# Opening of a two-pass expert kernel: zero products, GpSimd blocks, and another order of the weight chain

## What was changed

On TensorE two more products on zeros stand at the start (8, not 6), three follow every turned chunk, and eight stand between the weight chain and the wait for the expert tables. The 16 matmuls of the inverse come together ahead of the remainder of expert 6, where half stood ahead of expert 3 and half ahead of expert 4. Twelve of the sixteen blocks (4 to 15) are normalised by GpSimd and not by ScalarE, and stored in the order 1, 2, 3, 0. ScalarE loads the table for Exp ahead of the weight chain and takes the exponentials between its first two weight copies. At the start of both expert loops the first hidden products stand ahead of the third turned tile, and the first GELU ahead of the third copy.

```diff
@@ sync @@
-            for c in (0, 2, 1, 3):
+            for c in (1, 2, 3, 0):
                 sp.wait_ge(xn_ready[c], 1)
@@ gpsimd @@
+            for t in range(4, NB):
+                if t in (4, 8):
+                    pool.wait_ge(scale_ready, t // 8 + 1)
+                last = nc.gpsimd.tensor_scalar(xn[:, t, 1:D], x[:, t, 1:D], rstd[0][:, t:t + 1], shift[0][:, t:t + 1], ALU.mult, ALU.add)
+                if t % 4 == 3:
+                    last.then_inc(xn_ready[t // 4], 1)
@@ scalar, experts (TensorE's experts is changed alike) @@
-                for i in range(3):
-                    turned_high(n0 + i)
-                for i in range(2):
-                    gelu(n0 + i)
+                turned_high(n0)
+                turned_high(n0 + 1)
+                gelu(n0)
+                turned_high(n0 + 2)
+                gelu(n0 + 1)
@@ scalar, opening @@
-            sc.wait_ge(pool_set, 1)
...
-            first_rows(4)
-            first_rows(5)
-            first_rows(6)
-            first_rows(7).then_inc(xn_ready[1], 1)
+            nc.scalar.activation(spare[:, 8:9], eps[:], ACT.Exp)
             w1_hi(0)
+            probability(0, 0, NB, ld0)
             w1_hi(1)
             for e in range(EXPERTS):
                 w1_lo(e)
-                if e < 4:
-                    first_rows(8 + 2 * e)
-                    last = first_rows(9 + 2 * e)
-                    if e % 2:
-                        last.then_inc(xn_ready[2 + e // 2], 1)
                 if e + 2 < EXPERTS:
                     w1_hi(e + 2)
-            probability(0, 0, NB, ld0)
             nc.scalar.activation(spare[:, 1:2], eps[:], ACT.Gelu)
@@ tensor @@
-            keep_busy(6)
+            keep_busy(8)
...
                 raw_turn(c, 4 * c, 6 + c % 2)
+                keep_busy(3)
...
             for e in range(EXPERTS):
-                if e == 3:
-                    inverse(0)
-                if e == 4:
-                    inverse(NB // 2).then_inc(inverse_ready, 1)
+                if e == EXPERTS - 2:
+                    inverse().then_inc(inverse_ready, 1)
                 w1_remainder(e)
                 if e + 2 < EXPERTS:
                     w1_basis(e + 2)
+            keep_busy(8)
             pe.wait_ge(tables_ready, 1)
```

More of the change, by code:

```diff
@@ L120, in program @@
         warm = sb("warm", [P, HIDDEN], F16)
-        spare = sb("spare", [P, 8])
+        spare = sb("spare", [P, 9])
         iota16, negid16 = ch[:, H_IOTA:H_IOTA + P], ch[:, H_NEGID:H_NEGID + P]
@@ L586, in _ @@
             deviations(1)
-            sc.wait_ge(pool_set, 1)
-            def first_rows(t):
-                return normalize(t // 8, 0, (t,), lambda t: xn[:, t, 1:D])
-            first_rows(4)
-            first_rows(5)
-            first_rows(6)
-            first_rows(7).then_inc(xn_ready[1], 1)
+            nc.scalar.activation(spare[:, 8:9], eps[:], ACT.Exp)
             w1_hi(0)
+            probability(0, 0, NB, ld0)
             w1_hi(1)
@@ L1174, in experts @@
                 n0 = f * NT
[L1175 to L1178, removed]
+                turn(n0)
+                turn(n0 + 1)
+                hidden(n0)
+                turn(n0 + 2)
+                hidden(n0 + 1)
                 for i in range(NT):
@@ L1346, in _, with inverse @@
             logits(12, 4, 12).then_inc(logits_ready, 1)
-            def inverse(t0):
-                for t in range(t0, t0 + NB // 2):
+            def inverse():
+                for t in range(NB):
                     pe.wait_ge(inrow_ready, t + 1)
```

## The computation

```python
x = L0_attn_hidden_states                                   # 8 x 256 x 128
x = x + 0.5 * ffn(layernorm(x), Wr, br, W1, b1, W2, b2)
x = x + attn(layernorm(x), Wq, Wk, Wv, Wg, Wo, lepe_w, lepe_b)
x = x + 0.5 * ffn(layernorm(x), Wr, br, W1, b1, W2, b2)

def ffn(x, Wr, br, W1, b1, W2, b2):
    p = softmax(x @ Wr + br)
    h = gelu(einsum('bsd,edh->bseh', x, W1) + b1, approximate=False)
    y = einsum('bseh,ehd->bsed', h, W2) + b2
    return y[argmax(p)] * max(p)                            # of each token
```

## The kernel as it stood

| | |
|---|---|
| median of 3 runs | 233.25 us (232.73 to 237.4) |
| profiled execution, own time | 230.02 us |
| its span | 227.9 us |
| TensorE busy | 192.5 us (84%) |
| VectorE busy | 121.0 us (53%) |
| ScalarE busy | 109.6 us (48%) |
| GpSimd busy | 94.8 us (42%) |
| PE share of the chain that ended last | 50% |
| DMA share of it | 15% |

### Its profile

One profiled execution on the slowest core, in us unless ns is written; L12 is line 12 of the kernel. 1 busy time (PEld: TensorE's weight loads), 2 busy tenths in 40 slices (PEclk: granted clock), 3 DMA queues, 4 the chain that ended last, 5 costly groups with the idle time before them and its releaser, 6 DMA issues.

```text
span 227.9 us, 4740 instructions
## 1 busy us (share of the span) xinstructions
PE 192.5 (84%) x1544; PEld 148.8 (65%) x1544; DVE 121.0 (53%) x460; ACT 109.6 (48%) x271; POOL 94.8 (42%) x116
## 2 busy tenths in 40 slices
PE   7999692997999998799998997777687999999910
PEld 3973231896899997565766873655276989798800
DVE  1945941533142337978998849788577454111000
ACT  3445558444445476532323475464543545455400
POOL 4000027776343075471000000766162877777870
PEclk9999979799999999999999999955779999999985
DMA  7993314479557353114999910212532354432120
GB/s 178 366 390 119 92 49 150 139 245 352 189 155 240 131 174 83 47 46 161 387 380 380 367 39 0 91 50 86 214 85 47 50 72 51 70 50 37 15 16 3
DMA packets 26863, 33.02 MB, mean 145 GB/s; under 512 B 3512, under 2 KB 17976, under 8 KB 26840
## 3 DMA queue, kind: packets, MB, share of 16 engines
q1 hardware_dynamic: 18192, 26.05, 33.0%
q0 software_dynamic: 5072, 4.68, 11.5%
q10 hardware_dynamic: 3576, 2.00, 3.3%
HBM read 11.13 MB, written 15.23 MB: 116 GB/s over the span
## 4 chain that ended last, share of the span: by engine, by line
PE 50%; DMA 15%; DVE 13%; issue 6%; POOL 5%; ACT 5%; SPq 2%; POOLq 1%; DVEq 1%
PE bank L1169 12%; PE bank L1107 4%; DMA ringX<-rows 4%; DMA ring<-table 3%; PE bank L1127 3%; POOL w1f L396 3%; PE bank L1156 3%; DMA out<-ybuf,ringX 3%; PE bank L1157 3%; PE bank L1158 3%; PE bank L1102 2%; PE bank L1233 2%; PE bank L1235 2%; PE bank L1234 2%; POOL out L422 2%
## 5 line engine op out<-in xcount | busy, mean ns | idle before, releaser
L1169 PE MATMUL bank<-ring,act 128*128 128x128 f32 x304 | 44.0, 288 | 0.0
L422 POOL DMA_INDIRECT out<-ybuf,ringX x23 | 36.2, 1574 | 15.5 <-ACT ybuf L490 7.8
L389 POOL DMA_INDIRECT ringX<-rows,idx x23 | 22.8, 990 | 41.8 <-DMA rows<-xn 28.6
L861 DVE TENSOR_TENSOR xl<-bank,xh 128x128 f16<-128x128 f32 x46 | 13.2, 290 | 47.7 <-ACT xh L462 47.6
L1169 PEld LDWEIGHTS bank<-ring,act 128*128 128x128 f32 x304 | 36.8, 191 | 2.5
L415 POOL DMA_INDIRECT rows<-pay,pos x16 | 15.9, 992 | 50.4 <-DVE pos L793 39.3
L468 ACT ACTIVATE act<-bank 128x512 f32<-128x512 f32 x46 | 27.5, 597 | 17.1 <-PE bank L1158 14.1
L1156 PE MATMUL bank<-xh,ring 128*128 128x128 f16 x152 | 29.8, 230 | 3.6 <-DMA ring<-table 1.9
L1157 PE MATMUL bank<-xl,ring 128*128 128x128 f16 x152 | 29.8, 231 | 0.0
L1158 PE MATMUL bank<-xh,ring 128*128 128x128 f16 x152 | 29.7, 230 | 0.0
L462 ACT CAST xh<-bank 128x128 f16<-128x128 f32 x46 | 12.1, 264 | 31.7 <-PE bank L1144 31.7
(11 more groups left out here) (226 smaller groups left out, 404.2 us busy)
## 6 DMA issues: line engine op xcount, KB each, us to landing
rows<-padrow SPq DMA_DIRECT2D x4, 2080.0 KB, 16.1
ring<-table SPq DMA_DIRECT2D x13, 512.0 KB, 4.2
w1f<-w_in SPq DMA_DIRECT2D x4, 512.0 KB, 7.8
table<-w_in SPq DMA_DIRECT2D x4, 512.0 KB, 10.9
ringX<-rows SPq DMA_DIRECT2D x23, 65.0 KB, 1.9
sorted_y<-ybuf ACTq DMA_DIRECT2D x7, 192.0 KB, 3.2
x<-x_in SPq DMA_DIRECT2D x4, 256.0 KB, 5.4
rows<-xn SPq DMA_DIRECT2D x4, 256.0 KB, 2.3
```

Of the source, the lines that this page charges most:

```text
L389: nc.gpsimd.indirect_dma_start(out=ringX[:, n % RX, 0:D], out_offset=None, in_=rows0, in_offset=bass.IndirectOffsetOnAxis(ap=idx[:, n:n + ...
L422: nc.gpsimd.indirect_dma_start(out=out, out_offset=bass.IndirectOffsetOnAxis(ap=ringX[:, n % RX, D:D + 1].bitcast(U32), axis=0), in_=ybuf[ ...
L1169: last = nc.tensor.matmul(o, act[:, n % RING, c * P:(c + 1) * P], weights_of(n)[1][:, c * P:(c + 1) * P], start=False, stop=(c == HC - 1))
```

## Measured

Faster: a run takes 2.8% less time than it did.

The changed kernel takes 222.08 us, median of four runs (221.99 to 225.24), against 233.95 us for the kernel before, median of four (232.73 to 237.4). The ratio of the comparison is 0.9715, 95% interval 0.965 to 0.9781: faster by 2.9%, with an interval that reaches from 2.2 to 3.5%. The two medians alone would say 5.1%; the ratio is taken over the runs in the faster of two states into which executions fall, the medians over all of them, so the ratio is the number to go by. The profiled executions took 230.02 and 222.03 us, with spans of 227.9 and 220.1 us.

What follows compares the result with a forecast made beforehand. One opening chain, logits through gathers to the first expert tile, bounds up to about 40 us; first hidden products move from 39.79 to near 30.5, less one to two us for clock: 233.25 - 8 = 225.3 us, range 222 to 230.

Steps and rivals of the forecast that it cites:

- the one to two us taken off for a falling clock: Expert loop behind the opening: one to two us of the gain deducted because the clock falls while TensorE waits for rows.
- the zeros raise the clock: TensorE's opening: zero products hold the higher clock, logits and turned chunks halve, 10.3 us of work becoming about 5.
- the 2.6 us forecast: TensorE's opening: the twelve products on zeros cost about 2.6 us at full speed.
- the position chain follows by 4 us: Positions behind the ranks: ranks start near 15.7 us, from 19.81, and the position chain moves 4 us.
- gathers start near 26 us: Gathers: GpSimd's twelve blocks, about 0.4 us each, finish before 18 us, ending the store wait until 32.85; start near 26.
- ScalarE's relief brings the weights early: Expert weight branch: ScalarE drops the twelve blocks and converts weights unbroken until about 27 us.
- the branch: Side branch of the opening preparing expert weights, said to end near the main chain, at about 40 us.
- the first hidden product starts near 30.5 us: Start of the expert loop: first hidden products, 39.79 us before, would start near 30.5.

## Afterwards

### Why the prediction was right, and where its steps missed

The forecast was 225.3 us, 222 to 230, from 233.25; measured were 222.08 us and, in another set of runs, 225.89 us, with a ratio of 0.9715 (0.965 to 0.9781). The main cause is a pair. The zero products bring TensorE to its higher clock before the logits, and the sixteen index matmuls (the inverse), moved behind most of the weight chain, keep that chain from stopping. Together they bring the first hidden product of the expert loop from 39.79 to about 32 us. Neither does it alone: with only the zeros added to the kernel before it started at 38.33, with only the inverse moved at 37.66, with the whole change but its zeros in the opening at 36.10, and with the whole change but GpSimd's blocks, their order of stores and the moved Exp at 31.44. The new order of the first tiles and the eight zero products behind the weight chain were in the last of these too, and were never run alone, so their share of the joint gain is open.

That the sum came out near is in part luck: the loop started 1.8 us later than forecast, and the one to two us taken off for a falling clock weren't lost in the profiled execution.

- **That the zeros raise the clock.** Right. Sixteen logit records went from 3.21 to 1.70 us, the ranks from 19.81 to 16.05 (forecast 15.7), and with the zeros taken out of the changed kernel the ranks were at 20.26. The twelve behind the turned chunks cost 0.65 us for three, the 2.6 us forecast. That TensorE ran the whole opening at the lower speed was too wide: in the kernel before, basis pairs took 1.02 us from 20.48 on, and 1.91 again at 29.96.
- **That the position chain follows by 4 us.** Nearly: the index list came at 26.58 and not 30.14, 3.56 us.
- **That gathers start near 26 us, because GpSimd's blocks end the wait for the stored rows.** They started at 27.06, and waited for the index list and not for the stored rows, as forecast. But GpSimd's blocks weren't what ended that wait. With the inverse moved in the kernel before and nothing else changed, and again with ScalarE normalising the twelve blocks in the changed kernel, the first gather waited for the index list too (30.97 and 26.32 us). In the kernel before, ScalarE's last blocks stood behind weight copies that TensorE's stop held up (one waited 2.33 us, until 28.30). GpSimd took 6.30 us for twelve blocks, 0.53 each and not 0.4 (the 640-element product of 1.54 us, scaled by its elements, gives 0.31), and was done at 17.24, before the 18 forecast.
- **That ScalarE's relief brings the weights early.** The time was right (27.37 us, forecast 27), the cause was not. With ScalarE again normalising twelve blocks and loading both tables at the end, the weights were done at 26.87 us and the first hidden product came no later. Before, TensorE's stop of 1.89 us for the row selectors of the inverse, and basis matmuls of 1.91 us at the lower clock behind it, made them late. Moving the inverse alone brought them from 35.90 to 31.52. The prediction priced the branch as ScalarE's; it was TensorE's.
- **That the first hidden product starts near 30.5 us.** It started at 32.32, the largest miss. The second gathered tile was turned 3.63 us after its gather was issued (28.53 to 32.16), against 2.53 before (34.31 to 36.84). A load of expert weights is issued 0.95 to 0.96 us after the last weight half is done, so it now came at 28.33, amid the first gathers, where it came at 36.86 before. A repeat of the changed kernel took 4.28 us for the second tile, with the load at 27.90 and the gather at 27.91; two other kernels in which the two were issued within 0.1 us took 3.49 and 3.51, and one in which the load came 0.23 us behind the gather took 2.86. That the two transfers collide is read from these times; no run held the weight load back.
- **The new order of tiles**, to which the forecast gave no price, was worth about 1.5 us where the gathers are last, by one trace: with only the inverse moved, the second tile was there at 35.93 and the third at 37.39, and the first hidden product waited for the third. No run changed the order alone.
- **That one to two us are lost to a falling clock.** It fell, but not only now: between 32 and 38 us the granted clock was 0.77, 0.50 and 0.88 in windows of 2 us, and the kernel before had 0.85 for four and 0.50 for two microseconds at the same place in its program (37 to 43 us). The net loss was nil: 7.47 us at the first hidden product became 7.8 at the end. In a second profile of the same kernel the clock stood at 0.50 to 0.75 for some 9 us, from 49 us on, and the span was 3.6 us longer. The allowance was the difference between two executions, not a fixed cost.

### What to carry to other kernels

Where two branches must both arrive before a loop can start, undo or add the parts one at a time and look at the mark where they join, not at the total: here two parts that gain 1.5 and 2.1 us alone gain about 8 together with a small reorder of the first tiles and eight more zero products, and normalising on another engine, which looked like their equal, gained nothing. Keep TensorE fed with cheap products only where small matmuls stand on the path at the lower clock, and then see that no wait behind them gives the clock back. An opening's gain is better read at such a mark than from the total, since two executions of one program had the mark 0.03 us apart and the span 3.6. But one trace of a kernel can mislead at the mark too: two of the openings here lost 2.3 and 2.7 us to a clock that stayed or fell low in that execution.

### What the hardware showed beyond that

- Turned chunks and logits without a gap didn't bring TensorE to its higher clock: before, TensorE was busy without a gap from 4.86 us, and basis pairs at 15.05 and 17.57 still took 2.06 and 1.99 us; from the next pair on, at 20.48, they took 1.02 us. The page's clock row showed 1.00 all that time. The lengths of equal products are the better witness.
- The clock after the zeros isn't assured. In the changed kernel with the inverse back in its two old places, a basis pair took 2.00 us at 13.71, where it took 1.11 in the changed kernel, with the same TensorE instructions ahead of it. The start varies as well: the first turned chunk took 0.91 us in one profile of the changed kernel and 0.77 in another. The Trainium skill, "TensorE: Matmul & The Clock Gate", Part 1, says that the number of slow matmuls at a kernel's start varies from run to run; these two profiles agree.
- A stop of TensorE of the same length can leave the clock as it is or not. In the expert loop, waits for the load of expert weights of 1.55, 1.92 and 2.6 us (the changed kernel, the kernel before, the changed kernel without its zeros) were followed by a granted clock of 1.00, and waits of 1.58, 2.10 and 2.22 us (with the inverse in its old places, the changed kernel again, with ScalarE's old opening) by a fall to 0.50.
- VectorE was slower now and then while GpSimd normalised: two 128-element products at 14.40 and 14.90 us took 0.47 and 0.44 us, and 0.29 in the kernel before. It cost the position chain some 0.3 us in this profile; in the second profile of the same kernel the two took 0.29 and 0.35.
